# Layer 1's attention of a two-layer graph network, laid out with the features on the partitions

### What is the reference?

```python
def gat_layer(x, mask, W, a_src, a_dst, bias, concat):
    xl = (x @ W).reshape(B, N, H, F)
    e = leaky_relu(asrc[:, :, None, :] + adst[:, None, :, :], 0.2)   # asrc = xl . a_src, adst = xl . a_dst
    attn = softmax(where(mask[..., None], e, NEG_INF), axis=1)
    out = einsum('bsdh,bshf->bdhf', attn, xl)
    ...
h = elu(gat_layer(x, mask, W1, ..., concat=True))        # layer 1: 4 heads x 256
x = layernorm(x + gat_layer(h, mask, W2, ...))           # layer 2: 1 head x 512
Wh = x @ W
e = leaky(s_i[:, :, None] + s_j[:, None, :])             # layer 3, s = Wh . a
x = layernorm(x + leaky(softmax(where(adj > 0, e, -9e15), axis=1) @ Wh))
```

### What was edited?

`av1` now takes `xl` as the weights and the attention weights as the moving data, their high and low parts side by side (256 columns), so that its output has the features on the partitions; each product has two parts, which VectorE adds (`sum_parts`). The ELU goes back into the same bank, and `ht` and its transposes are gone. The second half shares its banks with `xl`'s third bank and with the score bank, so the bias addition of `xl` is done in two parts. The order of work on every engine is rearranged, and the norm of layer 3 comes one step later (`STEPS = B + 5`).

```diff
@@ TensorE
-                    for half in range(2):
-                        for k in (2 * half, 2 * half + 1):
-                            for n, v in enumerate((xl_hi, xl_lo)):
-                                pe.matmul(heads[:, half, (k % 2) * F:(k % 2 + 1) * F], p1_hi[:, k, :],
-                                          v[:, k * F:(k + 1) * F], start=(k % 2 == 0 and n == 0), stop=False,
...
-            def ht(g, half):
...
+                    if half == 1 and before_end(g + 1):
+                        wait(pe, xl_s, g + 1, 2)
                     for k in range(4):
+                        c = half * 4 + k
+                        pe.matmul(halves[half][:, k, :, :].rearrange("p v n -> p (v n)"), xl_hi[:, c * P:(c + 1) * P],
+                                  p1_hl[:, c // 2, :, :].rearrange("p v n -> p (v n)"), start=(k % 2 == 0), stop=False,
+                                  skip_group_check=True)
+                        mm = pe.matmul(halves[half][:, k, 0, :], xl_lo[:, c * P:(c + 1) * P], p1_hl[:, c // 2, 0, :],
+                                       start=False, stop=(k % 2 == 1), skip_group_check=True)
...
-                av1(i - 1)
-                xw3(i - 3, [0, 1, 2])
-                ht(i - 1, 0)
-                xw3(i - 3, [3])
+                av1(i - 1, 0)
+                xw3(i - 3, [0])
+                av1(i - 1, 1)
+                xw3(i - 3, [1, 2, 3])
                 pt2(i - 2)
-                ht(i - 1, 1)
-                hw2(i - 1, [0, 1])
+                hw2(i - 1, [0, 1, 2, 3])
                 av2(i - 2)
-                hw2(i - 1, [2, 3, 4, 5, 6, 7])
+                hw2(i - 1, [4, 5, 6, 7])
@@ ScalarE, one step
+                normalise3(i - 5, r - 5)
...
                 elu_exp(i - 1, 0)
-                elu_exp(i - 1, 1)
...
                 xl_halves(i)
+                ht_halves(i - 1, 0)
+                elu_exp(i - 1, 1)
+                wh_halves(i - 3)
+                ht_halves(i - 1, 1)
+                p2_halves(i - 2)
                 root_guess(i - 4, ln3, mv3_s, lnv3_s, guess3_s)
-                ht_halves(i - 1, 0)
-                p2_halves(i - 2)
-                ht_halves(i - 1, 1)
-                wh_halves(i - 3)
-                normalise3(i - 4, r - 4)
@@ VectorE
+            def sum_parts(g, half):
+                if live(g):
+                    wait(dve, av1_s, g, 2, 1 - half)
+                    wait(dve, h_s, g - 1, 2, 1 - half)
+                    dve.tensor_reduce(sums[:, half * 512:(half + 1) * 512].rearrange("p (k n) -> p k n", k=4),
+                                      halves[half].rearrange("p k v n -> p k n v"), AX.X, ALU.add).then_inc(sum_s, 1)
...
+                newton(i - 5, ln3, guess3_s, step3_s, factor3_s, rstd3_s, nmr3_s, res_s)
...
+                bias_xl(i, (0, 1))
                 att_xl(i, r)
-                bias_xl(i)
+                bias_xl(i, (2,))
+                sum_parts(i - 1, 0)
                 denominator(i - 2, den2, rden2, p2_s, 1, y2_s, rden2_s)
                 elu(i - 1, 0)
-                statistics(i - 4, ln3, y3, y3_s, bn3_s, mv3_s)
-                elu(i - 1, 1)
+                sum_parts(i - 1, 1)
...
-                newton(i - 4, ln3, guess3_s, step3_s, factor3_s, rstd3_s, nmr3_s, res_s)
                 ht_rest(i - 1, 0)
-                p2_rest(i - 2)
+                elu(i - 1, 1)
                 att_wh(i - 3, r - 3)
                 ht_rest(i - 1, 1)
+                p2_rest(i - 2)
+                statistics(i - 4, ln3, y3, y3_s, bn3_s, mv3_s)
```

More of the change, by code:

```diff
@@ L53, in resnorm_gat_kernel @@
     RING = 5
-    STEPS = B + 4
+    STEPS = B + 5
     with ExitStack() as ctx:
@@ L84, in resnorm_gat_kernel @@
         z1, e1, p1 = sb("z1", [P, H, N]), sb("e1", [P, H, N]), sb("p1", [P, H, N])
-        p1_hi, p1_lo = sb("p1_hi", [P, H, N], F32R), sb("p1_lo", [P, H, N], F32R)
+        p1_hl = sb("p1_hl", [P, H, 2, N], F32R)
         nmax1 = sb("nmax1", [P, H])
@@ L88, in resnorm_gat_kernel @@
         p1_n = sb("p1_n", [P, H, N])
-        ex, h = sb("ex", [P, HF]), sb("h", [P, HF])
+        ex, sums = sb("ex", [P, HF]), sb("sums", [P, HF])
         ht_hi, ht_lo = sb("ht_hi", [P, HF], F32R), sb("ht_lo", [P, HF], F32R)
@@ L110, in resnorm_gat_kernel @@
         att3_d = nc.dram_tensor("att3_d", (2, N), F32, kind="Internal").ap()
-        wide = ctx.enter_context(nc.psum_tensor("wide", [P, 3, 512], F32))
+        wide_score = ctx.enter_context(nc.psum_tensor("wide_score", [P, 4, 512], F32))
         pair = ctx.enter_context(nc.psum_tensor("pair", [P, 2, 512], F32))
         heads = ctx.enter_context(nc.psum_tensor("heads", [P, 2, 512], F32))
-        score = ctx.enter_context(nc.psum_tensor("score", [P, 512], F32))
+        wide, score = wide_score[:, 0:3, :], wide_score[:, 3, :]
+        p2_turned = wide_score[:, 0, 512 - N:512]
+        halves = [t.rearrange("p a (c v n) -> p (a c) v n", c=2, v=2) for t in (heads[:, :, :], wide_score[:, 2:4, :])]
         vectors1_in, vectors2_in, vectors3_in, bias_in = map(
@@ L131, in resnorm_gat_kernel @@
             sem, ("xt_hi_s", "xt_lo_s", "x_b2_s", "mask0_s", "mask1_s"))
-        (xw1_s, pt1_s, av1_s, ht_s) = map(sem, ("xw1_s", "pt1_s", "av1_s", "ht_s"))
+        (xw1_s, pt1_s, av1_s) = map(sem, ("xw1_s", "pt1_s", "av1_s"))
         (hw2_s, pt2_s, av2_s, x1t_s) = map(sem, ("hw2_s", "pt2_s", "av2_s", "x1t_s"))
@@ L138, in resnorm_gat_kernel @@
             sem, ("nmax1_s", "z1_s", "e1_s", "p1_s", "rden1_s", "p1_hi_s", "p1_lo_s"))
-        (p1_n_s, ex_s, h_s, ht_hi_s, ht_lo_s) = map(sem, ("p1_n_s", "ex_s", "h_s", "ht_hi_s", "ht_lo_s"))
+        (p1_n_s, sum_s, ex_s, h_s, ht_hi_s, ht_lo_s) = map(sem, ("p1_n_s", "sum_s", "ex_s", "h_s", "ht_hi_s", "ht_lo_s"))
         (att2_s, x2_hi_s, x2_lo_s, nmax2_s, z2_s, e2_s, p2_s, rden2_s, p2_hi_s, p2_lo_s) = map(
@@ L173, in run @@
                 step(i, i)
-        a1_rows = (h, ex)
+        a1_rows = (sums, ex)
         a2_rows, a3_rows = res, x1
@@ L297, in step @@
                 load_xt(i + 2, r + 2)
+                store_res(i - 5, r - 5)
                 columns1(i, r)
@@ L304, in step @@
                 back3(i - 3, r - 3)
-                store_res(i - 4, r - 4)
             load_xt(0, 0)
@@ L350, in xw1 @@
                     wait(pe, xt_lo_s, g)
-                    wait(pe, xl_s, g - 1)
+                    wait(pe, xl_s, g - 1, 2)
                     wait(pe, wh_lo_s, g - 4)
-                    wait(pe, p2_lo_s, g - 3)
                 for k in kts:
@@ L375, in pt2, with av1 @@
                     wait(pe, p2_s, g)
[L376 to L380, removed]
+                    pe.transpose(p2_turned, p2[:, :], ident[:, :]).then_inc(pt2_s, 1)
+            def av1(g, half):
                 if live(g):
                     wait(pe, p1_hi_s, g)
+                    wait(pe, p1_lo_s, g)
                     wait(pe, xl_hi_s, g)
@@ L400, in ht @@
-            def ht(g, half):
-                if live(g):
-                    wait(pe, h_s, g, 2, 1 - half)
-                    for k in range(4):
-                        f = half * 4 + k
-                        mm = pe.transpose(heads[:, half, k * P:(k + 1) * P], h[:, f * P:(f + 1) * P], ident[:, :])
-                    mm.then_inc(ht_s, 1)
+                    if half == 1 and before_end(g + 1):
+                        wait(pe, xl_s, g + 1, 2)
+                    for k in range(4):
+                        c = half * 4 + k
[4 more added lines that the diff above has]
+                                       start=False, stop=(k % 2 == 1), skip_group_check=True)
@@ L408, in hw2 @@
+                    mm.then_inc(av1_s, 1)
             def hw2(g, kts):
@@ L438, in av2 @@
                 if live(g):
+                    if before_end(g + 1):
+                        wait(pe, ht_hi_s, g + 1, 2)
+                        wait(pe, ht_lo_s, g + 1, 2)
                     wait(pe, p2_hi_s, g)
@@ L442, in av2 @@
                     wait(pe, x2_lo_s, g)
-                    av_wide(score[:, :], p2_hi, p2_lo, x2_hi, x2_lo, av2_s)
+                    av_wide(score, p2_hi, p2_lo, x2_hi, x2_lo, av2_s)
             def x1t(g, r):
@@ L464, in xw3 @@
                     if before_end(g + 3):
-                        wait(pe, xl_s, g + 3)
+                        wait(pe, xl_s, g + 3, 2, 1)
                 for k in kts:
@@ L529, in xl_halves @@
                 if live(g):
-                    wait(act, xl_s, g)
+                    wait(act, xl_s, g, 2)
                     wait(act, av1_s, g - 1, 2)
@@ L556, in p1_halves @@
                     wait(act, av1_s, g - 1, 2)
-                    act.activation(p1_hi[:, :, :].rearrange("p a b -> p (a b)"), score[:, :],
+                    act.activation(p1_hl[:, :, 0, :], score.rearrange("p (a b) -> p a b", a=H),
                                    ACT.Copy).then_inc(p1_hi_s, 1)
@@ L561, in elu_exp @@
                 if live(g):
-                    wait(act, av1_s, g, 2, 1 - b)
+                    wait(act, sum_s, g, 2, 1 - b)
```

(56 more changed lines are left out.)

### What did one profiled run look like?

How to read it: one execution, slowest core, us unless ns; L and a number is a source line. 1 busy time by engine, 2 the same in 40 slices (tenths; PEclk the granted TensorE clock), 3 DMA queues, 4 the chain that set the end, 5 groups by cost and what they waited for, 6 DMA issues and landing times.

```text
span 2606.2 us, 58767 instructions
## 1 busy us (share of the span) xinstructions
PE 2488.2 (95%) x18304; PEld 2417.4 (93%) x18304; DVE 1850.8 (71%) x4724; ACT 1874.7 (72%) x4750; POOL 1352.7 (52%) x1302
## 2 busy tenths in 40 slices
PE   2899999999999999999999999999999999999995
PEld 2899999999999999999999999999999999999994
DVE  7577777777777777777776776777777776776774
ACT  2577777777777777777777777777777777777774
POOL 6455555555555555555555555555555555555551
PEclk8999999999999999999999999999999999999997
DMA  4122122222222122221222122221222122122110
GB/s 153 45 68 64 63 71 62 63 71 61 63 71 62 63 71 62 63 72 61 63 71 63 62 72 61 63 71 62 63 69 64 63 72 61 63 71 62 63 62 22
DMA packets 138693, 171.73 MB, mean 66 GB/s; under 512 B 20752, under 2 KB 69904, under 8 KB 138384
## 3 DMA queue, kind: packets, MB, share of 16 engines
q1 hardware_dynamic: 138384, 167.97, 20.7%
HBM read 133.96 MB, written 33.95 MB: 64 GB/s over the span
## 4 chain that ended last, share of the span: by engine, by line
issue 35%; PE 33%; POOL 22%; ACT 5%; DVE 4%; DMA 1%; POOLq 0%; SPq 0%; DVEq 0%; ACTq 0%
PE wide L336 14%; PE pair L336 11%; POOL xl_lo L982 7%; POOL p_n L921 3%; POOL x_b L934 3%; POOL y L967 2%; POOL mask L955 2%; PE heads L389 2%; ACT lr L637 2%; POOL z L928 2%; POOL z L948 1%; POOL mask L959 1%; DVE ht_lo L765 1%; PE score L432 1%; PE pair L432 1%
## 5 line engine op out<-in xcount | busy, mean ns | idle before, releaser
L336 PE MATMUL pair<-w_hi,ht_hi 128*128 128x258 f32 x2048 | 422.6, 288 | 35.3 <-DVE ht_lo L765 35.3
L336 PE MATMUL pair<-w_lo,ht_hi 128*128 128x258 f32 x2048 | 414.9, 284 | 0.0
L336 PE MATMUL pair<-w_hi,ht_lo 128*128 128x258 f32 x2048 | 414.4, 283 | 0.0
L336 PEld LDWEIGHTS pair<-w_hi,ht_hi 128*128 128x128 f32 x2048 | 325.2, 189 | 73.5 <-issue 62.1
L982 POOL TENSOR_TENSOR xl_lo<-xl,xl_hi 128x1024 fp32r<-128x1024 f32 x128 | 304.8, 2381 | 159.1 <-ACT xl_hi L532 159.1
L336 PE MATMUL wide<-w_hi,xt_hi 128*128 128x344 f32 x1536 | 348.1, 335 | 40.0 <-POOL w_lo L915 28.7
L336 PE MATMUL wide<-w_lo,xt_hi 128*128 128x344 f32 x1536 | 327.7, 322 | 0.0
L336 PE MATMUL wide<-w_hi,xt_lo 128*128 128x344 f32 x1536 | 325.4, 320 | 0.0
L336 PEld LDWEIGHTS pair<-w_hi,ht_lo 128*128 128x128 f32 x2048 | 320.0, 191 | 0.0
L336 PEld LDWEIGHTS pair<-w_lo,ht_hi 128*128 128x128 f32 x2048 | 317.8, 190 | 0.0
L967 POOL TENSOR_TENSOR y<-lr,x 128x512 f32<-128x512 f32 x128 | 164.7, 1287 | 253.5 <-ACT lr L637 253.5
(11 more groups left out here) (113 smaller groups left out, 6402.6 us busy)
## 6 DMA issues: line engine op xcount, KB each, us to landing
xt<-in_x_t SPq DMA_DIRECT2D x128, 256.0 KB, 3.2
rows<-att_d SPq DMA_DIRECT2D x128, 256.0 KB, 3.4
x_in<-in_x SPq DMA_DIRECT2D x128, 256.0 KB, 3.6
out<-res SPq DMA_DIRECT2D x128, 256.0 KB, 3.1
rows<-att_d SPq DMA_DIRECT2D x256, 64.0 KB, 3.1
adj<-in_adj_t SPq DMA_DIRECT2D x128, 64.0 KB, 3.1
att_d<-att1t SPq DMA_DIRECT2D x512, 0.5 KB
w_raw<-in_w SPq DMA_DIRECT2D x9, 512.0 KB, 3.7
```

The costliest lines, as they stand in the source:

```text
L336: mm = pe.matmul(d, lhs[a], rhs[b](ch), start=(k == 0 and n == 0), stop=(k == kts - 1 and n == 2), skip_group_check=True)
```

### What were the times without the change?

| | us |
|---|---|
| time, median of 3 runs (2611.25 to 2612.71) | 2611.45 |
| profiled execution: its own time | 2608.03 |
| profiled execution: span | 2606.2 |
| TensorE busy | 2488.2 (95%) |
| ScalarE busy | 1874.7 (72%) |
| VectorE busy | 1850.8 (71%) |
| GpSimd busy | 1352.7 (52%) |
| TensorE waiting for VectorE's `ht_lo` | 35.3 (128 times) |

### What was expected?

TensorE bounds the kernel before (19.5 us a step); after, VectorE's in-order chain makes it 21 to 22 us. An increase of 1.0 to 2.5 us over 128 graphs, likeliest about 190 us in all, gives 2800 us, range 2600 to 2950.

### What happened to the run time?

Slower: a run takes 8.2% more time than it did.

| | before | after |
|---|---|---|
| time, median, us | 2611.77 (2611.25 to 2612.71) | 2826.54 (2825.04 to 2827.06) |
| ratio to before, 95% interval | | 1.0821 (1.0802 to 1.0840) |
| span of the profiled execution, us | 2606.2 | 2824.9 |
| VectorE busy, us | 1850.8 | 2099.7 |
| TensorE busy, us | 2488.2 (95%) | 2512.1 (89%) |

The changed kernel is 214.8 us slower, 1.7 us for each of 128 graphs. The mean clock is the same to 0.2%, so the clock is not the cause.

A forecast was written before the change was run, and what follows sets the result against it.

The forecast's parts named there:

- TensorE set the step before: In steady state of the kernel before, TensorE is busy 2173 of 2200 us; a step takes 19.5 us.
- the change relieves it by about 0.4 us a step: On TensorE, fewer 256-column matmuls and no four transposes, against eight added 128-column matmuls: about 0.4 us less a step.
- Four transposes had been put at 0.4 us: On TensorE, four transposes hold up the next matmul by about 0.4 us, so eight take 0.8.
- the 0.09 to 0.12 us that had been assumed: Each 128-column matmul lies between a transpose (0.09) and a 256-column matmul (0.12); eight add 0.7 to 1.0 us.
- the sums cost 2.4 us of VectorE and the divided bias addition 0.15 us: On VectorE, two 1024-element reductions of about 1.2 us add 2.4 us; cutting the 1.19 us bias addition adds about 0.15.
- VectorE's work would grow to 16.7 us a step: VectorE's work per step rises from 14.1 us to 16.7 us.
- TensorE would then stall behind one in-order chain: Summation, exponential, ELU, high and low part, twice, delay the work behind them; TensorE idles, step 21 to 22 us.
- the old waits: Of VectorE's 5.4 us idle a step, 3.8 us not spent waiting for TensorE; if they stay, the step is 20.5 us.
- the predicted loss of about 190 us: Whole kernel: 1.0 to 2.5 us more per step over 128 graphs, 130 to 320 us lost, likeliest about 190.
- The way to a faster kernel that the prediction named: Sums and waits fit VectorE's idle time; TensorE saves 0.4 us a step and 35 us of waits: about 2525 us; faster 0.2.

### Why the prediction came out right in time and direction, and what it missed

The changed kernel took 2826.5 us where 2800 us (2600 to 2950) had been predicted, against 2611.8 us before. The main cause of the loss is the summation of the two parts on VectorE, in the chain from layer 1's attention to layer 2's projection: with the sums left out (the exponential and the ELU read the first part from PSUM), and the matmuls unchanged, the kernel took 2633.4 us, so 193 of the 215 us go with them. Of these, 88 us (2826.5 - 2738.7) come from a collision of VectorE with GpSimd that the sums bring about, and 105 us (2738.7 - 2633.4) from the sums and their waits themselves.

- That TensorE set the step before and that the change relieves it by about 0.4 us a step: it held, at about 0.3 us. Without the sums, the stretch from the attention to layer 2's projection took 5.38 us in the place of 5.75, and 0.06 us of that is a shorter wait for `ht_lo`. Four transposes had been put at 0.4 us; their starts give 0.35 (1303.09 - 1302.74). A matmul of 128 columns took 0.11 us when 24 of them stood in the place of 16 matmuls, near the upper end of the 0.09 to 0.12 us that had been assumed, and hardly less than one of 256 columns.
- That the sums cost 2.4 us of VectorE and the divided bias addition 0.15 us: it held (2 x 1.22 us; 865 + 475 - 1191 = 149 ns).
- That VectorE's work would grow to 16.7 us a step: too much. Its busy time is 16.0 us, although the ELU's wait counts in it. One part of the difference is that another instruction, the low part of layer 3's attention weights (`p3_lo`), became 0.38 us shorter (925 to 540 ns); another is that durations of instructions that follow one another closely overlap at their ends (a sum from 1408.88 lasts 1.22 us, and the next instruction starts at 1410.01), so that they do not simply add to busy time.
- That TensorE would then stall behind one in-order chain, with a step of 20.5 us if the old waits stayed and 21 to 22 us by the layout of the durations: the measured step is 21.2 us. TensorE's share of busy time fell from 95% to 89%, and its waits for VectorE rose from 35 us for `ht_lo` to 108 us for `ht_lo` and 104 us for `p2_lo`, the low part of layer 2's attention weights.
- What failed is the step that put VectorE's added work at the sums (2.4 us) and the divided bias addition (0.15 us) alone; it took for granted that the ELU keeps its duration. The second half's ELU took 1.31 us in the place of 0.69. Before, it read one operand from PSUM and one from SBUF; with sums it reads both from SBUF, and it ended 0.55 us after GpSimd's `xl_lo` (the low part of layer 1's projection), which had been running when it started. The delay reached TensorE through `p2_lo`, which the changed order puts behind the second half; what it gives to keep `p2_lo` ahead of it was not tried. With the exponential put into PSUM, and no other change, it took 0.70 us and the kernel 2738.7 us, 88 us less. The Trainium skill states in SBUF — State Buffer, section "Who interferes with whom", that a VectorE instruction with two SBUF inputs contends with a GpSimd instruction that reads SBUF. By the Trainium skill, SBUF — State Buffer, section "Summary: rules for kernel authors", the second to issue is blocked until the first finishes. The trace agrees, with 1.31 us against 0.70 us. That the time came so near to 2800 us is thus in part luck: the predicted loss of about 190 us held no such collision, and without it the kernel lost about 128 us (2738.7 against 2610.4 us), at the low end of the 130 to 320 us that had been predicted.
- The way to a faster kernel that the prediction named, that the sums fit into VectorE's idle time, failed at the order in the chain, not at VectorE's total: it was idle 5.2 us of every step, as the next instruction in its order waited for ScalarE while TensorE waited for that chain.

Some 23 us remain even without the sums (2633.4 against 2610.4 us), although TensorE has less to do. One step of that kernel's trace puts them at the transposes of `x1`, where TensorE now waits for a norm that is finished later in the step: 2.08 us in the place of 1.76 for that stretch, and 0.16 us more in layer 2's projection (1420.50 - 1413.79 = 6.71 us against 6.55). Which move in the order of work does it was not tried.

Two runs tell how the sums could be had otherwise. With the parts accumulated by TensorE in 24 matmuls of 128 columns, the kernel took 2718.9 us: TensorE waited no longer than without sums, but had 0.7 us more to do in every step. And with two such sums a step added to the kernel before, with its layout and its order of work, it took 3161.4 us, so sums at these places slow the old layout too; about 190 us of the increase, by an estimate from one step, is the lower TensorE clock behind the waits.

### What carries over to other kernels?

Work moved from the engine that sets the step to one with idle time is free only if the idle time lies at that place of the chain: compare the start of each link with the moment at which the limiting engine wants its end. Before moving an operand from PSUM to SBUF, look at what GpSimd runs at that moment, as a VectorE instruction with two operands in SBUF may wait for its end; the second part of a PSUM pair, once read, is a free place for an intermediate.

### What did the runs show of the hardware?

- A wait for GpSimd also fits the rows of an operation that the change leaves alone: `p3_lo`, the low part of layer 3's attention weights, a VectorE instruction on 128 x 128 with both tensors in SBUF, took 925 ns before and 540 ns after; before, it started 0.48 us into GpSimd's `x_b` (1296.82 against 1296.34), after, 0.89 us into it (1406.00 against 1405.11), and in both it ended about 0.15 us after `x_b`. The two rows, before and after:

```profile
L847 DVE SCALAR_TENSOR_TENSOR p_lo<-p,rden,p_hi 128x128 fp32r<-128x128 f32 x128 | 118.4, 925 | 60.3 <-ACT p_hi L631 60.3
```

```profile
L861 DVE SCALAR_TENSOR_TENSOR p_lo<-p,rden,p_hi 128x128 fp32r<-128x128 f32 x128 | 69.1, 540 | 60.2 <-ACT p_hi L630 60.2
```

- In the kernel before with two sums a step added on VectorE, TensorE was busy 1.2 of 4 us and then ran at a granted clock of 0.50, 1.2 GHz, with 10 matmuls in 2 us against 18; the mean clock of that kernel was 0.921. The same matmuls of layer 2 then took 8.02 us in the place of 6.55. The kernel after, whose stalls are shorter and stand apart, kept 0.987. The Trainium skill, TensorE: Matmul & The Clock Gate, section "What's actually happening", calls the throttled state the default that activity releases; these windows agree with it, with 0.50 behind the idle stretch and 0.74 on average in the 2 us after that.
